# A count matrix kept as running sums in memory, with the subtraction moved from GpSimd to the pass that reads it

## The chip, the cores and the metric

The kernel runs on one core of a Trainium2 chip. The metric is the device time of one execution in microseconds (us). Three runs of the kernel before took 6745.81, 6745.83 and 6747.96 us; the median is 6745.83 us.

## The reference

Four graph layers follow each other on 3125 nodes with 128 features and 50000 edges; all work is in 32-bit floats at the interfaces. The change touches the second layer's input and its averaging. The second layer averages, for each source node, the features of the nodes that its edges lead to, and the third layer uses the same edges summed the other way round:

```python
# second layer
neigh_sum = segment_sum(user_states[edge_dst], edge_src, num_segments=n)
counts = segment_sum(ones(E), edge_src, num_segments=n)
neigh_mean = neigh_sum / maximum(counts, 1.0)[:, None]
neigh_msg = where(counts[:, None] > 0, neigh_mean @ W_neigh.T + b_neigh, 0)
x = layernorm(x + relu(x @ W_self.T + b_self + neigh_msg))
# third layer, three rounds
agg = segment_sum(m[src], dst, num_segments=n)
```

The kernel does both sums as dense matrix products with a matrix of edge counts: entry (d, s) says how many edges lead from s to d. The edges are sorted by destination.

## The kernel before

Nodes are padded to 3200, which makes 25 tiles (`NT`) of 128 nodes. The count matrix is so 3200 x 3200 in float32: 25 row blocks of 128 rows (destinations), each 1600 KB.

**Building the count matrix (`adjacency`).** The edges stand in 416 tiles (`T`) of up to 128 edges, and each edge tile belongs to one row block; the first row blocks have many edge tiles, the last few. For an edge tile, VectorE (DVE) makes two one-hot matrices in float16, `hot_d` (128 x 128, L1582) and `hot_s` (128 x 3200, L1583), in a ring of four. TensorE (PE) multiplies them with seven matmuls, one for each bank of PSUM (six of 512 columns and one of 128, L1601), and adds on top of what the banks hold. PSUM is never cleared between row blocks: after a row block it holds the running sum over all edge tiles so far. At the end of each row block ScalarE (ACT) copies the running sum into `cum` in two instructions, 2048 and 1152 columns (L1616, L1617), and PE may not go on with a bank of one half before that half is copied (`s_cum`, two semaphores, L1600). GpSimd (POOL) then subtracts the running sum of the row block before (L1569), and SP's queue stores the difference as a row block of `adjacency` (L1623). PE works in batches of 16 edge tiles: at the start of each, its sequencer loads 16 tile numbers into registers (L1592).

**Averaging (`neighbours`, called by `sage`).** It reads the 25 row blocks again (SP's queue, L1675, a ring of three), multiplies each with the node features into banks 0 to 6 (L1689), transposes its 25 pieces of 128 x 128 with PE (L1692) into bank 7, and copies the transposes out, ACT and DVE in turn (L1708, L1719). Since there is one bank for the transposes, each group of four waits until the group before is copied out (`taken`). The transposed row block `flip` is stored in `adjacency_t` in pieces of 128 floats (L1670), and DVE sums it over its rows (L1721) and adds that to the degrees (L1722). SP's queue asks for the next row block, then stores a finished one. The third layer reads `adjacency_t` later.

The stages stand behind each other with a barrier between them; each engine's instructions run in the order in which they are written.

Of the kernel before, what the change touches and what calls it, by code (L numbers as in the profile page):

```python
# [16 lines left out]
P = 128  # L17
# [1509 lines left out]
    link(dve.tensor_copy(parts[2], rest))  # L1527


def adjacency(nc, k, order, adj):  # L1530

    s = k.s
    T, NT, NP = s.T, s.NT, s.NP
    RING, BATCH = 4, 16
    half = 4 * 512
    rows = adj.rearrange("(t p) c -> t p c", p=P)
    with ExitStack() as ctx:
        def sb(n, shape, dt):
            return ctx.enter_context(nc.sbuf_tensor(f"adj_{n}", shape, dt))
# [1 line left out]
        def sem(n):  # L1541
# [8 lines left out]
        row = sb("row", [P, 2, NP], F32)  # L1550
        s_wide, s_hot, s_zero, s_tile, s_row, s_d = (sem(n) for n in (
            "s_wide", "s_hot", "s_zero", "s_tile", "s_row", "s_d"))
        s_cum = [sem(f"s_cum{h}") for h in range(2)]
        s_st = [sem(f"s_st{h}") for h in range(2)]
        acc = flat(k.psum[:, :, :])
        with nc.Block() as block:
            @block.gpsimd
            def _(pool):
                pool.iota(wide[:, :], [[1, NP]], base=-(NP // 2), channel_multiplier=0,
                          allow_small_or_imprecise_dtypes=True).then_inc(s_wide, 1)  # L1560
                for j in range(NT):
                    for h in range(2):
                        pool.wait_ge(s_cum[h], j + 2)
                    if j >= 2:
                        pool.wait_ge(s_st[j % 2], 16 * (j // 2))
                    if j == 0:
                        pool.tensor_copy(row[:, 0, :], cum[:, 0, :]).then_inc(s_row, 1)
                    else:
# [16 lines left out]
            @block.tensor  # L1585
            def _(pe):
                free(pe, s_tile, by=RING)
                pe.wait_ge(s_zero, 1)
                for b in range(7):
                    pe.matmul(k.psum[:, b, :], zero[:, 0:P], zero[:, :], start=True, stop=False, skip_group_check=True)  # L1590
                with pe.Fori(0, T // BATCH) as i:
                    _, node_tile = nc.values_load_multi_w_load_instructions(  # L1592
                        order.tile[0:1, ds(i * BATCH, BATCH)], engines=(mybir.EngineType.PE,), min_val=0, max_val=NT - 1)
                    for u in range(BATCH):
                        q = u % RING
                        pe.wait_ge(s_hot, i * BATCH + (u + 1))
                        for b in range(7):
                            a, n = b * 512, min(512, NP - b * 512)
                            if b in (0, 4):
                                pe.wait_ge(s_cum[b // 4], node_tile[u] + 1)  # L1600
                            last = pe.matmul(k.psum[:, b, 0:n], hot_d[:, q, :], hot_s[:, q, a:a + n],  # L1601
                                             start=False, stop=False, skip_group_check=True)
                        last.then_inc(s_tile, 1)

            @block.scalar
            def _(act):
                free(act, *s_cum)
                for j in range(NT):
# [5 lines left out]
                    if j >= 2:  # L1614
                        act.wait_ge(s_row, j - 1)
                    act.activation(cum[:, j % 3, 0:half], acc[:, 0:half], ACT.Copy).then_inc(s_cum[0], 1)  # L1616
                    act.activation(cum[:, j % 3, half:NP], acc[:, half:NP], ACT.Copy).then_inc(s_cum[1], 1)  # L1617

            @block.sync
            def _(sp):  # L1620
                for j in range(NT):
                    sp.wait_ge(s_row, j + 1)
                    sp.dma_start(rows[j], row[:, j % 2, :]).then_inc(s_st[j % 2], 16)  # L1623
                sp.wait_ge(s_st[0], 16 * ((NT + 1) // 2))
                sp.wait_ge(s_st[1], 16 * (NT // 2))


def columns_of(NP):

    return [(b, b * 512, min(512, NP - b * 512)) for b in range(-(-NP // 512))]  # L1630


def neighbours(nc, k, X, adj, adj_t, total, degree):

    s = k.s
    NT, NP = s.NT, s.NP
    RING = 3
    rows = adj.rearrange("(t p) c -> t p c", p=P)
    rows_t = adj_t.rearrange("(t p) c -> p t c", p=P)
    parts = columns_of(NP)  # L1640
    C = len(parts)
    with ExitStack() as ctx:
        def sb(n, shape, dt):
            return ctx.enter_context(nc.sbuf_tensor(f"nb_{n}", shape, dt))
# [1 line left out]
        def sem(n):  # L1646
            return ctx.enter_context(signal(nc, f"nb_{n}"))

        a = sb("a", [P, RING, NP], F32)
        flip = sb("flip", [P, 2, NT, P], F32)  # L1650
        part = sb("part", [P, NT], F32)
        s_in = [sem(f"s_in{q}") for q in range(RING)]
        s_st = [sem(f"s_st{h}") for h in range(2)]
        s_tr, s_act, s_dve, s_d = (sem(n) for n in ("s_tr", "s_act", "s_dve", "s_d"))

        def taken(eng, group):

            by_act, by_dve = (group + 1) // 2, group // 2
            if by_act:
                eng.wait_ge(s_act, by_act)  # L1660
            if by_dve:
                eng.wait_ge(s_dve, by_dve)

        with nc.Block() as block:
            @block.sync
            def _(sp):
                def store(j):
                    taken(sp, (j + 1) * C)
                    with nc.allow_non_contiguous_dma("blocks of the transpose"):
                        sp.dma_start(rows_t[:, :, j * P:(j + 1) * P], flip[:, j % 2, :, :]).then_inc(s_st[j % 2], 16)  # L1670

                for j in range(NT):
                    if j >= RING:
                        sp.wait_ge(s_tr, C * (j - RING + 1))
                    sp.dma_start(a[:, j % RING, :], rows[j]).then_inc(s_in[j % RING], 16)  # L1675
                    if j >= RING:
                        store(j - RING)
                for j in range(NT - RING, NT):
                    store(j)
                sp.wait_ge(s_st[0], 16 * ((NT + 1) // 2))  # L1680
                sp.wait_ge(s_st[1], 16 * (NT // 2))

            @block.tensor
            def _(pe):
                for j in range(NT):
                    q = j % RING
                    pe.wait_ge(s_in[q], 16 * (j // RING + 1))
                    for b, at, n in parts:
                        pe.matmul(k.psum[:, b, 0:n], X[:, j, :], a[:, q, at:at + n], start=j == 0, stop=j == NT - 1)  # L1689
                        taken(pe, j * C + b)  # L1690
                        for u in range(n // P):
                            last = pe.transpose(k.psum[:, 7, u * P:(u + 1) * P], a[:, q, at + u * P:at + (u + 1) * P],  # L1692
                                                k.ident[:, :])
                        last.then_inc(s_tr, 1)

            def empty(eng, j, b, at, n, copy):
                if j >= 2:
                    eng.wait_ge(s_st[j % 2], 16 * (j // 2))
                    eng.wait_ge(s_d, 2 * (j - 1))
                eng.wait_ge(s_tr, j * C + b + 1)  # L1700
                return copy(flip[:, j % 2, at // P:(at + n) // P, :], k.psum[:, 7, 0:n].rearrange("p (a b) -> p a b", b=P))

            @block.scalar
            def _(act):
                for j in range(NT):
                    for b, at, n in parts:
                        if (j * C + b) % 2 == 0:
                            empty(act, j, b, at, n, lambda d, x: act.activation(d, x, ACT.Copy)).then_inc(s_act, 1)  # L1708
                act.wait_ge(s_tr, NT * C)
                act.activation(total[:, 0:4 * 512], flat(k.psum[:, 0:4, :]), ACT.Copy)  # L1710

            @block.vector
            def _(dve):
                c = Chain(dve, s_d)
                dve.memset(degree[:, :], 0.0)
                for j in range(NT):
                    for b, at, n in parts:
                        if (j * C + b) % 2 == 1:
                            empty(dve, j, b, at, n, lambda d, x: dve.tensor_copy(d, x)).then_inc(s_dve, 1)  # L1719
                    taken(dve, (j + 1) * C)  # L1720
                    c.link(dve.tensor_reduce(part[:, :], flip[:, j % 2, :, :], AX.X, ALU.add))  # L1721
                    c.link(dve.tensor_tensor(degree[:, :], degree[:, :], part[:, :], ALU.add))  # L1722
                dve.wait_ge(s_tr, NT * C)
                dve.tensor_copy(total[:, 4 * 512:NP], flat(k.psum[:, 4:7, :])[:, 0:NP - 4 * 512])


def sage(nc, k, X, W, adj, adj_t):
# [434 lines left out]
```

## Time and profile before

| | |
|---|---|
| median of three runs | 6745.83 us |
| profiled execution: its own time | 6756.53 us |
| its span, first to last instruction | 6754.6 us |
| building the count matrix | about 674 to 1518 us of the span |
| averaging | about 3918 to 4250 us of the span |
| granted TensorE clock, mean | 0.709 of full speed |

The trace has for each instruction its start, its length, how long its engine had been idle before it and whose signal ended that idle time. A stage's time is read from where its last wait ends.

### The profile page before, as it was taken

How to read it: one execution, taken by the hardware profiler on the slowest of the kernel's cores; microseconds unless marked ns; L12 is line 12 of the kernel's file. 1: busy time of each engine (PE TensorE's matmuls, PEld its weight loads, DVE VectorE, ACT ScalarE, POOL GpSimd, SP SyncE). 2: the span in 40 equal slices, each digit the busy share in tenths (PEclk: the TensorE clock that was granted, in tenths of full speed). 3: DMA queues.
4: the chain of work that ended last, by engine and by line, in shares of the span. 5: the costliest groups of instructions: out<-in, count | busy, mean ns of one | idle time of the engine just before them, and what ended most of it. 6: DMA issues, size and time to landing. Idle time of an engine off the chain costs nothing. (4 is left out here: it accounts for less than half of the span.)

```text
span 6754.6 us, 115472 instructions
## 1 busy us (share of the span) xinstructions
PE 4903.4 (73%) x29014; PEld 3241.7 (48%) x29015; DVE 4372.8 (65%) x9646; ACT 1347.6 (20%) x3284; POOL 2253.8 (33%) x1798
## 2 busy tenths in 40 slices
PE   3685887766777775778888567499846888838886
PEld 1253433323366664336666333354535666527775
DVE  8978777764477776448777644411255777846666
ACT  3610001110122221013222111100012222212222
POOL 1500012230076660017665000000007676527773
PEclk7955989888855556885555689799975666655555
DMA  0003001111444440134444068266404443323332
GB/s 4 0 0 162 10 39 49 68 78 46 159 149 130 132 128 15 48 149 146 132 133 124 8 204 256 92 233 243 179 24 146 116 123 113 90 52 105 108 106 61
DMA packets 353880, 702.31 MB, mean 104 GB/s; under 512 B 54924, under 2 KB 263661, under 8 KB 330989
## 3 DMA queue, kind: packets, MB, share of 16 engines
q1 hardware_dynamic: 280301, 506.60, 21.7%
q0 software_dynamic: 73216, 192.01, 11.1%
q14 instruction: 274, 2.24, 0.1%
q8 instruction: 89, 1.46, 0.1%
HBM read 530.23 MB, written 168.19 MB: 103 GB/s over the span
## 5 line engine op out<-in xcount | busy, mean ns | idle before, releaser
L1017 POOL DMA_INDIRECT g_e_got<-relation_table,g_e_idx x832 | 907.8, 1091 | 1283.6 <-ACT g_e_idx L939 1062.6
L1017 POOL DMA_INDIRECT ga_e_got<-gat_table,ga_e_idx x416 | 565.0, 1358 | 1596.8 <-ACT ga_e_idx L939 1480.2
L1601 PE MATMUL psum<-adj_hot_s,adj_hot_d 128*128 128x512 f16 (+1 forms) x2912 | 648.6, 387 | 182.7 <-issue 81.9
L1017 POOL DMA_INDIRECT gb_e_got<-gat_table,gb_e_idx x416 | 473.2, 1137 | 326.1 <-ACT gb_e_idx L939 211.2
L1601 PEld LDWEIGHTS psum<-adj_hot_s,adj_hot_d 128*128 128x128 f16 x2912 | 282.9, 105 | 548.9 <-issue 240.2
L1111 PE MATMUL psum<-g_e_wtd,g_e_hot 128*128 128x136 f32 x1664 | 450.8, 443 | 49.4 <-DVE g_e_wtd L1252 37.4
L1583 DVE TENSOR_SCALAR adj_hot_s<-adj_wide,adj_node 128x3200 f16<-128x3200 f16 x416 | 434.8, 1045 | 0.0
L1099 PE MATMUL psum<-g_e_peaks,g_e_hot_p 128*128 x2496 | 309.1, 183 | 156.8 <-DVE g_e_diff L1245 99.1
L1111 PEld LDWEIGHTS psum<-g_e_wtd,g_e_hot 128*128 128x128 f32 x1664 | 374.4, 313 | 93.6 <-issue 51.2
L1059 PE MATMUL psum<-g_q,g_e_hot_q 128*128 x2496 | 342.1, 291 | 93.0 <-issue 67.6
L1826 PE MATMUL psum<-ggn_adj_buf,ggn_M 128*128 128x512 f32 (+1 forms) x1050 | 403.7, 547 | 2.5 <-PEq L636 2.5
L1582 DVE TENSOR_SCALAR adj_hot_d<-iota,by_dst_local 128x128 f16<-128x128 f16 x416 | 236.0, 567 | 203.8 <-PE psum L1601 170.7
L1099 PEld LDWEIGHTS psum<-g_e_peaks,g_e_hot_p 128*128 128x128 bf16 x2496 | 247.7, 104 | 232.5 <-issue 177.0
L1111 PE MATMUL psum<-ga_e_wtd,ga_e_hot 128*128 128x260 f32 x832 | 350.4, 594 | 9.0 <-DVE ga_e_wtd L1252 3.8
L1569 POOL TENSOR_TENSOR adj_row<-adj_cum 128x3200 f32<-128x3200 f32 x24 | 166.3, 6930 | 535.8 <-ACT adj_cum L1617 509.0
L1059 PEld LDWEIGHTS psum<-g_q,g_e_hot_q 128*128 128x128 bf16 x2496 | 263.2, 109 | 163.1 <-issue 105.0
L1267 DVE TENSOR_TENSOR g_acc<-g_acc,psum 128x136 f32 x832 | 241.7, 290 | 84.2 <-PE psum L1111 30.0
L1826 PEld LDWEIGHTS psum<-ggn_adj_buf,ggn_M 128*128 128x128 f32 x1050 | 188.0, 190 | 218.2 <-issue 218.2
L1111 PEld LDWEIGHTS psum<-ga_e_wtd,ga_e_hot 128*128 128x128 f32 x832 | 234.8, 299 | 86.6 <-DVE ga_h L1267 17.5
L1841 DVE COPY ggn_a_t<-psum 128x512 f32<-128x512 f32 x9 | 6.2, 692 | 400.0 <-PE psum L1826 400.0
L1156 DVE TENSOR_TENSOR g_e_prod<-g_e_got,psum 128x512 f32<-128x512 f32 x208 | 142.5, 685 | 162.2 <-issue 105.3
L1111 PE MATMUL psum<-gb_e_wtd,gb_e_hot 128*128 128x129 f32 x832 | 221.6, 445 | 24.7 <-DVE gb_e_wtd L1252 17.8
(516 smaller groups left out, 9471.9 us busy)
## 6 DMA issues: line engine op xcount, KB each, us to landing
ggn_adj_buf<-adjacency_t SPq DMA_DIRECT2D x75, 1600.0 KB, 7.2
relation_table<-g_tab_out SPq DMA_DIRECT2D x50, 1024.0 KB, 3.8
adjacency<-adj_row SPq DMA_DIRECT2D x25, 1600.0 KB, 5.2
nb_a<-adjacency SPq DMA_DIRECT2D x25, 1600.0 KB, 7.3
adjacency_t<-nb_flip SPq DMA_DIRECT2D x25, 1600.0 KB, 11.6
g_e_hot_q<-by_dst_gather SPq DMA_DIRECT2D x208, 128.0 KB, 2.3
g_e_hot<-by_dst_scatter SPq DMA_DIRECT2D x52, 512.0 KB
g_e_hot_p<-by_dst_gather SPq DMA_DIRECT2D x208, 128.0 KB, 2.1
```

The lines of the kernel that those rows point to most:

```text
L1017: pool.indirect_dma_start(got[:, q, u, :], None, table[:, :], bass.IndirectOffsetOnAxis(ap=idx[:, q, u:u + 1], axis=0)).then_inc(s_got[q], 16)
L1059: last = pe.matmul(k.psum[:, Q_BANK + q % 2, u * qw:(u + 1) * qw], hot_q[:, q, u * P:(u + 1) * P], queries[:, part, ds(tiles[u] * qw, qw)] ...
L1099: last = pe.matmul(k.psum[:, PEAK_BANK, u * heads:(u + 1) * heads], hot_p[:, q, u * P:(u + 1) * P], peaks3[:, part, ds(tiles[u] * heads, h ...
L1111: pe.matmul(k.psum[:, SUM_BANK + u, 0:FW], hot[:, b, q * GRP + u, :], wtd[:, q, u, :], start=True, stop=True).then_inc(s_sum[u], 1)
L1156: dve.tensor_tensor(pr, got[:, q, :, 0:D], ps, ALU.mult).then_inc(s_used[q], 1)
L1267: dve.tensor_tensor(to, to, k.psum[:, SUM_BANK + u, 0:FW], ALU.add).then_inc(s_acc[u], 1)
L1569: pool.tensor_tensor(row[:, j % 2, :], cum[:, j % 3, :], cum[:, (j - 1) % 3, :], ALU.subtract).then_inc(s_row, 1)
L1582: dve.tensor_scalar(hot_d[:, q, :], k.iota16[:, 0:P], order.local[:, t], None, ALU.is_equal)
L1583: dve.tensor_scalar(hot_s[:, q, :], wide[:, :], node[:, t], None, ALU.is_equal).then_inc(s_hot, 1)
L1601: last = pe.matmul(k.psum[:, b, 0:n], hot_d[:, q, :], hot_s[:, q, a:a + n], start=False, stop=False, skip_group_check=True)
L1826: pe.matmul(k.psum[:, b, 0:n], M[:, j, :], stream.buf[:, q, at:at + n], start=j == 0, stop=j == NT - 1).then_inc(stream.s_used, 1)
L1841: dve.tensor_copy(out_t[:, at:at + n], k.psum[:, b, 0:n])
```

## The change

POOL no longer subtracts: `adjacency` stores ACT's running sums as they are, from a ring of three, and ACT copies bank by bank with a semaphore for each bank, on which PE waits before each of its seven matmuls.

`neighbours` reads the running sums, and DVE subtracts the block before from each. It runs over the matrix twice, first over the left 2048 columns (`side` 0, banks 0 to 3), then over the right 1152 (banks 4 to 6), each time through all 25 row blocks: 50 steps where there were 25. The other side's banks take the transposes, so that four (then three) groups can be under way; ACT alone copies them out. DVE subtracts step i, then sums the degrees of step i - 2.

```diff
@@ adjacency: POOL, PE, ACT, SP
-                for j in range(NT):
-                    for h in range(2):
-                        pool.wait_ge(s_cum[h], j + 2)
...
-                        pool.tensor_tensor(row[:, j % 2, :], cum[:, j % 3, :], cum[:, (j - 1) % 3, :],
-                                           ALU.subtract).then_inc(s_row, 1)
...
-                            if b in (0, 4):
-                                pe.wait_ge(s_cum[b // 4], node_tile[u] + 1)
-                            last = pe.matmul(k.psum[:, b, 0:n], hot_d[:, q, :], hot_s[:, q, a:a + n],
+                        for b, at, n in parts:
+                            pe.wait_ge(s_cum[b], node_tile[u] + 1)
+                            last = pe.matmul(k.psum[:, b, 0:n], hot_d[:, q, :], hot_s[:, q, at:at + n],
...
-                    if j >= 2:
-                        act.wait_ge(s_row, j - 1)
-                    act.activation(cum[:, j % 3, 0:half], acc[:, 0:half], ACT.Copy).then_inc(s_cum[0], 1)
-                    act.activation(cum[:, j % 3, half:NP], acc[:, half:NP], ACT.Copy).then_inc(s_cum[1], 1)
+                    if j >= 3:
+                        act.wait_ge(s_st[j % 3], 16 * (j // 3))
+                    for b, at, n in parts:
+                        act.activation(cum[:, j % 3, at:at + n], k.psum[:, b, 0:n], ACT.Copy).then_inc(s_cum[b], 1)
...
-                    sp.wait_ge(s_row, j + 1)
-                    sp.dma_start(rows[j], row[:, j % 2, :]).then_inc(s_st[j % 2], 16)
+                    for b, at, n in parts:
+                        sp.wait_ge(s_cum[b], j + 2)
+                    sp.dma_start(rows[j], cum[:, j % 3, :]).then_inc(s_st[j % 3], 16)
@@ neighbours: SP
+                for i, (side, j) in enumerate(steps_of):
+                    at, n, q = sides[side][0][1], width(i), i % (RING + 1)
+                    if i >= RING + 1:
+                        sp.wait_ge(s_a, i - RING + 1)
+                    sp.dma_start(cum[:, q, 0:n], rows[j][:, at:at + n]).then_inc(s_in[q], 16)
+                    if i >= RING:
+                        store(i - RING)
@@ neighbours: DVE
+                    dve.wait_ge(s_in[q], 16 * (i // (RING + 1) + 1))
+                    if i >= 2:
+                        dve.wait_ge(s_tr, ends(i - 2))
+                    if j == 0:
+                        dve.tensor_copy(a[:, i % 2, 0:n], cum[:, q, 0:n]).then_inc(s_a, 1)
+                    else:
+                        dve.tensor_tensor(a[:, i % 2, 0:n], cum[:, q, 0:n], cum[:, (i - 1) % (RING + 1), 0:n],
+                                          ALU.subtract).then_inc(s_a, 1)
+                    if i >= 2:
+                        degrees(i - 2)
@@ neighbours: PE
+                    if g == before[side, j]:
+                        pe.wait_ge(s_a, i + 1)
+                    if side == 1 and j == 0:
+                        pe.wait_ge(s_act, before[1, 0])
+                    at -= sides[side][0][1]
+                    pe.matmul(k.psum[:, b, 0:n], X[:, j, :], a[:, i % 2, at:at + n], start=j == 0, stop=j == NT - 1)
+                    if j >= 1:
+                        pe.wait_ge(s_act, g - len(sides[side]) + 1)
+                    elif side == 1:
+                        pe.wait_ge(s_total, 1)
+                    for u in range(n // P):
+                        last = pe.transpose(k.psum[:, bank_of(g), u * P:(u + 1) * P],
+                                            a[:, i % 2, at + u * P:at + (u + 1) * P], k.ident[:, :])
@@ neighbours: ACT
+                    if i >= 2 and g == before[side, j]:
+                        act.wait_ge(s_st[i % 2], 16 * (i // 2))
+                        act.wait_ge(s_d, 2 * (i - 1) + 1)
+                    act.wait_ge(s_tr, g + 1)
+                    act.activation(flip[:, i % 2, at // P:(at + n) // P, :],
+                                   k.psum[:, bank_of(g), 0:n].rearrange("p (a b) -> p a b", b=P), ACT.Copy).then_inc(s_act, 1)
```

The order of instructions on POOL from the end of the stage before `adjacency` to its own end, as a piece of the difference (L70 clears semaphores between stages):

```order
-L1557 UNCONDITIONAL_BRANCH
-L1559 IOTA adj_wide 128x3200
-L1567 COPY adj_row<-adj_cum 128x3200
-L1569 TENSOR_TENSOR adj_row<-adj_cum 128x3200 x24
-L1556 UNCONDITIONAL_BRANCH
-L70 ISA x45
+L1559 UNCONDITIONAL_BRANCH
+L1561 IOTA adj_wide 128x3200
+L1558 UNCONDITIONAL_BRANCH
+L70 ISA x50
```

The copy and the 24 subtractions are gone from POOL; it has nothing to do in this stage after the first instruction.

The order on DVE at the start of `neighbours`, in the kernel before (`nb_flip` is the transposed row block, `sage_cnt` the degrees):

```order
L1712 UNCONDITIONAL_BRANCH
L1715 MEMSET sage_cnt 128x25
L1719 COPY nb_flip<-psum 128x512 x3
L1721 TENSOR_REDUCE nb_part<-nb_flip 128x25
L1722 TENSOR_TENSOR sage_cnt<-sage_cnt,nb_part 128x25
L1719 COPY nb_flip<-psum 128x512 x3
L1719 COPY nb_flip<-psum 128x128
```

The same place in the changed kernel (`nb_cum` holds running sums as loaded, `nb_a` the counts):

```order
L1683 UNCONDITIONAL_BRANCH
L1686 MEMSET sage_cnt 128x25
L1701 COPY nb_a<-nb_cum 128x2048
L1703 TENSOR_TENSOR nb_a<-nb_cum 128x2048 x2
L1692 TENSOR_REDUCE nb_part<-nb_flip 128x16
L1693 TENSOR_TENSOR sage_cnt<-sage_cnt,nb_part 128x16
L1703 TENSOR_TENSOR nb_a<-nb_cum 128x2048
```

The copies out of PSUM have left DVE; a subtraction stands ahead of each sum of degrees, and the sum belongs to the step two before.

## Rows read from the trace of the kernel before

**Rows 1.** Page, part 5: line, engine, operation, count | busy us, mean ns | idle before.

```profile
L1601 PEld LDWEIGHTS psum<-adj_hot_s,adj_hot_d 128*128 128x128 f16 x2912 | 282.9, 105 | 548.9 <-issue 240.2
```

**Rows 2.** Windows in the building stage: us, busy time and (count) of each engine, clock, DMA.

```profile
706.00:724.00 18.00, 18.00 (x95) 8.55 (x93) 16.25 (x28) 0.00 (x0) 0.00 (x0) 1.00 0.00 0
674.00:805.00 131.00, 115.52 (x567) 53.16 (x567) 101.07 (x169) 0.28 (x1) 0.00 (x0) 0.96 0.00 0
805.00:1503.00 698.00, 533.12 (x2345) 229.75 (x2345) 524.33 (x664) 69.47 (x49) 162.26 (x24) 0.89 0.13 56
```

**Rows 3.** Waits in 660 to 1525 us: who, for whom, us, times, longest.

```profile
PE psum L1601 <- issue: 81.9, 22, 7.0
...
PE psum L1601 <- DVE adj_hot_s L1583: 52.6, 20, 3.4
```

**Rows 4.** Timeline around one row block's end: start, us, engine [idle before <-releaser].

```profile
832.16 23.21 PE L1601 MATMUL psum<-adj_hot_s,adj_hot_d 128*128 128x512 f16 x112 [2.85 <-issue]
...
862.85 1.88 ACT L1616 ACTIVATE adj_cum<-psum 128x2048 f32<-128x2048 f32 x1 [55.24 <-PE psum L1601]
...
864.63 1.12 ACT L1617 ACTIVATE adj_cum<-psum 128x1152 f32<-128x1152 f32 x1
...
864.79 7.40 PE L1601 MATMUL psum<-adj_hot_s,adj_hot_d 128*128 128x512 f16 x28 [1.97 <-ACT adj_cum L1616]
...
865.91 6.94 POOL L1569 TENSOR_TENSOR adj_row<-adj_cum 128x3200 f32<-128x3200 f32 x1 [55.29 <-ACT adj_cum L1617]
...
867.09 5.81 DVE L1582 TENSOR_SCALAR adj_hot_d<-iota,by_dst_local 128x128 f16<-128x128 f16 x1 [2.92 <-PE psum L1601]
...
872.82 1.04 DVE L1583 TENSOR_SCALAR adj_hot_s<-adj_wide,adj_node 128x3200 f16<-128x3200 f16 x1
...
873.94 1.04 DVE L1583 TENSOR_SCALAR adj_hot_s<-adj_wide,adj_node 128x3200 f16<-128x3200 f16 x1
...
873.99 6.22 PE L1601 MATMUL psum<-adj_hot_s,adj_hot_d 128*128 128x512 f16 x31 [1.80 <-DVE adj_hot_s L1583]
```

**Rows 5.** Timeline at the building stage's end, as in rows 4.

```profile
1504.60 1.12 ACT L1617 ACTIVATE adj_cum<-psum 128x1152 f32<-128x1152 f32 x1
...
1512.80 0.32 SPq L1623 DMA_DIRECT2D adjacency<-adj_row  x1
```

**Rows 6.** One window over the averaging, columns as in rows 2.

```profile
3924.00:4243.00 319.00, 245.41 (x975) 126.27 (x975) 143.77 (x136) 48.63 (x89) 0.00 (x0) 0.93 0.80 246
```

**Rows 7.** Waits in the averaging, 3900 to 4260 us, as in rows 3.

```profile
PE psum L1692 <- DVE nb_flip L1719: 62.8, 38, 2.9
```

```profile
SPq L1675 <- PE psum L1692: 269.5, 22, 16.6
```

**Rows 8.** All instructions on nb_flip: ns min/median/max, starts; last line its store's landing.

```profile
L1708 ACT ACTIVATE nb_flip<-psum x88: 277/597/598, 3927.4 to 4242.5; 128x512 f32<-128x512 f32 x75, 128x128 f32<-128x128 f32 x13
...
L1721 DVE TENSOR_REDUCE nb_part<-nb_flip x25: 3487/3487/3489, 3936.0 to 4242.8; 128x25 f32<-128x3200 f32 x25
...
DMA to landing us min/median/max: 7.1/11.6/12.7
```

**Rows 9.** The same for nb_a: how long its load takes to land.

```profile
DMA to landing us min/median/max: 6.6/7.3/13.4
```

**Rows 10.** Timeline in the averaging: its first loads, one bank's work, its end.

```profile
3917.83 18.21 SPq L1675 DMA_DIRECT2D nb_a<-adjacency  x4
...
3974.60 1.02 PE L1689 MATMUL psum<-nb_a,X 128*128 128x512 f32 x2
...
3975.89 1.02 PE L1689 MATMUL psum<-nb_a,X 128*128 128x512 f32 x2
```

```profile
4242.79 0.36 SPq L1670 DMA_DIRECT2D adjacency_t<-nb_flip  x1
...
4250.25 0.35 SPq L1323 DMA_DIRECT2D sage_w<-in_L_gnn_W_self  x1
```

**Rows 11.** One subtraction-like instruction elsewhere: ns min/median/max, start, form.

```profile
L2137 DVE TENSOR_TENSOR X<-X x1: 3493/3493/3493, 3895.3 to 3895.3; 128x3200 f32<-128x3200 f32 x1
```

More of the change, by code:

```diff
@@ L1534, in adjacency @@
     RING, BATCH = 4, 16
-    half = 4 * 512
-    rows = adj.rearrange("(t p) c -> t p c", p=P)
+    rows = counts.rearrange("(t p) c -> t p c", p=P)
+    parts = columns_of(NP)
     with ExitStack() as ctx:
@@ L1637, in neighbours @@
     RING = 3
-    rows = adj.rearrange("(t p) c -> t p c", p=P)
+    rows = counts.rearrange("(t p) c -> t p c", p=P)
     rows_t = adj_t.rearrange("(t p) c -> p t c", p=P)
-    parts = columns_of(NP)
-    C = len(parts)
+    sides = (columns_of(NP)[:4], columns_of(NP)[4:])
+    groups = [(side, j, b, at, n) for side in range(2) for j in range(NT) for b, at, n in sides[side]]
+    before = {(side, j): i for i, (side, j, b, _, _) in reversed(list(enumerate(groups))) if b == sides[side][0][0]}
+    WB = 4 * 512
     with ExitStack() as ctx:
@@ L1666, in _, with store @@
             def _(sp):
-                def store(j):
-                    taken(sp, (j + 1) * C)
+                def store(i):
+                    side, j = steps_of[i]
+                    at, n = sides[side][0][1], width(i)
+                    sp.wait_ge(s_act, ends(i))
                     with nc.allow_non_contiguous_dma("blocks of the transpose"):
[L1670 to L1710, printed above, removed]
+                        sp.dma_start(rows_t[:, at // P:(at + n) // P, j * P:(j + 1) * P],
+                                     flip[:, i % 2, 0:n // P, :]).then_inc(s_st[i % 2], 16)
@@ L1712, in _ @@
+                sp.wait_ge(s_st[1], 16 * NT)
             @block.vector
@@ L1714, in _ @@
                 c = Chain(dve, s_d)
[L1715 to L1722, printed above, removed]
@@ new lines, in _ @@
+                degrees(2 * NT - 2)
+                degrees(2 * NT - 1)
+                dve.wait_ge(s_tr, len(groups))
+                dve.tensor_copy(total[:, WB:NP], flat(k.psum[:, 4:7, :])[:, 0:NP - WB])
+            @block.tensor
+            def _(pe):
+                for g, (side, j, b, at, n) in enumerate(groups):
+                    i = side * NT + j
+                    if g == before[side, j]:
[11 more added lines that the diff above has]
+                                            a[:, i % 2, at + u * P:at + (u + 1) * P], k.ident[:, :])
+                    last.then_inc(s_tr, 1)
@@ new lines, in _ @@
+            @block.scalar
+            def _(act):
+                for g, (side, j, b, at, n) in enumerate(groups):
+                    i = side * NT + j
+                    at -= sides[side][0][1]
+                    if i >= 2 and g == before[side, j]:
[4 more added lines that the diff above has]
+                                   k.psum[:, bank_of(g), 0:n].rearrange("p (a b) -> p a b", b=P), ACT.Copy).then_inc(s_act, 1)
+                    if g == before[1, 0] - 1:
+                        act.activation(total[:, 0:WB], flat(k.psum[:, 0:4, :]), ACT.Copy).then_inc(s_total, 1)
```

66 lines of the change are left out of this document (35 added, 31 removed).

## The prediction

> **What bounds the kernel now.** I read the page first, then the two stages that the change touches, each in its own windows and waits; the rest of the program keeps its instructions.
>
> Building the count matrix is PE's stage, and its undisturbed pace stands in the first window: in 18 us PE began 93 weight loads, 93 / 7 = 13.3 edge tiles, 1.35 us each, at full granted clock [rows 2]. Streaming 3200 columns at the 2.4 GHz level takes 3200 / 2400 = 1.333 us, so nothing else costs much inside a tile. Before the first row block ends, 567 matmuls = 81 tiles take 131 us, 1.62 us each; what is added there is the batch starts, idle 2.85 us each [rows 4], and a clock of 0.96. After it, 2345 / 7 = 335 tiles take 698 us, 2.08 us each, at 0.89 [rows 2]. At the first pace they would take 335 x 131 / 81 = 542 us. So **156 us** hang on the 24 row block ends inside that stretch.
>
> The timeline around one end shows how. ACT begins its copies at 862.85; PE idles 1.97 us for the first, and the second ends at 864.63 + 1.12 = 865.75, 2.90 us after ACT's start [rows 4]. Three more matmuls (0.48 us at full clock) finish the tile, so it takes 2.90 + 0.05 + 0.48 = 3.43 us instead of 1.35: 2.1 us x 24 = 50 us. Then POOL subtracts for 6.94 us from 865.91, and DVE's small one-hot, begun at 867.09, ends only with POOL, 5.81 us later; PE uses up the ring and idles 1.80 us for `hot_s` [rows 4]. Such waits sum to 52.6 us, and "issue" waits to 81.9 us in 22 pieces [rows 3]; the plain batch start is 2.85, so 81.9 - 22 x 2.85 = 19 us of them are the same stall run into a batch start. That is 71 us. The remaining 156 - 50 - 71 = 35 us go with the lower clock, less batch starts that stalls now hide.
>
> Averaging lasts from 3917.83 to 4250.25, 332.4 us [rows 10]. Here PE waits for the one bank of transposes: 62.8 us for DVE in 38 pieces up to 2.9 us, because the sum of degrees (3.49 us) stands ahead of a copy [rows 7, 8], and shorter ones for every group. Loads wait for PE (269.5 us on SP's queue [rows 7]), not PE for loads; but the DMA engines already have a share of 0.80 at 246 GB/s [rows 6], so they are next.
>
> **The change part by part.**
>
> *POOL's subtraction in the building stage goes.* No instruction takes its place there, so DVE's one-hots run through: 1.12 us per tile with its ring empty (872.82 to 873.94 [rows 4]) against PE's 1.35. The 71 us of PE idle time vanish, but up to three batch starts that a stall hid come back: 26 batches, one at the start, 22 "issue" waits seen, 3 x 2.85 = 9 us. Net 62.
>
> *ACT copies bank by bank.* The copies' lengths stand in the averaging: 597 ns for 512 columns, 277 for 128 [rows 8]; in a row the next begins 0.10 us before the last ends (862.85 + 1.88 against 864.63 [rows 4]). Seven end 6 x 0.50 + 0.28 = 3.28 us after the start, where two ended after 2.90. PE starts after 0.6 us instead of 1.9 and follows ACT bank by bank, and finishes its tile at about 3.28 + 0.05 + 0.05 = 3.4 us, as before: 24 x 0.03, say 1 us gained. ACT is otherwise idle; the copies' later end is in this sum.
>
> *The clock.* Each idle time of PE at an end falls from 1.97 us to about 0.65 followed by six of 0.3; their sum stays. The 35 us can stay or go; no row shows PE paced like this. Bounds 0 and 35 + 9 (the 9 taken off above were net in the 156), and I take the middle. By the Trainium skill's page "TensorE: Matmul & The Clock Gate", section "A second HAM failure mode: psum-queue depth-cycling", a PE that idles briefly between groups while it cycles through PSUM banks keeps losing its clock. By that rule the clock term would be zero; here it is a rival below.
>
> Together: between 1 + 62 = 63 and 156 - 49 = 107 us; I take 85.
>
> *Seven waits per edge tile instead of two.* 5 x 416 = 2080 waits more. Of the 1.35 us, 0.02 are not streaming [rows 2], and they hold three waits already, so one that is already met costs at most 0.006 us: 0 to 13 us; I take 0, since they ride on weight loads that run beside matmuls.
>
> *The stage's end.* Now the last store is issued at 1512.80, 7.08 us after ACT's last copy ends at 1505.72 [rows 5], because POOL subtracts in between. This goes, and ACT ends 0.4 later: 6.7 us. The ring of three stores in place of two adds no wait: row blocks end 698 / 24 = 29 us apart on the mean [rows 2].
>
> Building stage: 85 + 6.7 = **92 us** (70 to 114).
>
> *Averaging: PE.* With a free bank, a group takes the pace seen where no wait lies between: 3974.60 to 3975.89, 1.29 us for matmul and four transposes [rows 10]. A row block is 6.25 groups, 8.1 us; now it is (4242.79 - 3924.4) / 25 = 12.7, with 3924.4 = 3917.83 + 6.6 for the first load [rows 9, 10].
>
> *Averaging: DVE.* The subtraction is priced by an addition of two blocks of 128x3200, 3493 ns [rows 11]; cut in two it costs one more start, say 0.15 us, as does the sum of degrees (3487 [rows 8]). 2 x 3.65 and about 0.7 for the additions and links is 8.0 us per row block, behind PE's by a hair. In a step of the right side it is 1.4 + 1.4 + 0.4 = 3.2 against PE's 2.3 groups, 2.9. A subtraction that waits for its load holds up the sum of degrees behind it, for which ACT waits before it overwrites `flip`; that sum belongs to two steps back, so a step of slack lies between.
>
> *Averaging: ACT.* All copies: 6 x 0.6 + 0.28 = 3.9 us per row block. Hidden.
>
> *Averaging: DMA.* The bytes stay: 2 x 1.638 MB per row block. At share 1 the mix would move 246 / 0.80 = 307 GB/s [rows 6]: 10.7 us. From below: three loads asked for at once land from 6.6 to 13.4 us after issue, at least 3.4 each, so a load's fixed part is at most 3.2; a store behind a load lands after 11.6 [rows 8, 9], so the pair works at least 8.4. DMA is therefore the new bound, 8.4 to 10.7; I take 10.0, nearer the rate measured over the whole mix.
>
> *Two halves.* Twice as many transfers of about half the size, same queue, four loads ahead. One more beginning lies inside: before the right side PE waits for the last copy and for ACT's copy of the first 2048 sums (an instruction of 1.9 us like L1616 [rows 4]), 2.6 us. First load 0.64 of 3.4 + 3.2 = 5.4, first copy 1.2; last store 0.36 of it, about 4.2 instead of 7.5 (4242.79 to 4250.25 [rows 10]). Fixed parts together 13.4.
>
> Averaging: 25 x 10.0 + 13.4 = 263 us, **69 us** less (52 to 109).
>
> *Seven semaphores more* to clear on POOL between stages: priced at nothing, no row times them.
>
> **Sum.** 92 + 69 = 161 us. From the profiled execution's 6756.5 us that leaves 6595.5; it lies 10.7 above the median of the runs shown, 6745.83, so against these 6745.8 - 161 = **6585 us**. With all bounds: 70 + 52 - 13 = 109 to 114 + 109 = 223 less, 6523 to 6637.
>
> **The rivals.**
>
> *The clock falls at every row block end as now.* For it: the idle time at an end stays the same in sum. Against it: every long single idle time there goes. Then building gains 63 + 6.7 = 70: 6746 - 70 - 69 = 6607. The section of the Trainium skill named above speaks for this one. Chance 0.28.
>
> *The halves expose the fixed part of transfers.* For it: a load's 3.2 us are paid twice per row block and each store's landing frees one of two `flip` buffers. Against it: loads asked for at once land 3.4 apart, so the fixed part overlaps, and four are asked for ahead. If one more is exposed per row block, 25 x 3.2 = 80 us: averaging 11 slower, 6746 - 92 + 11 = 6665. By the Trainium skill's page "SBUF — State Buffer", section 'The DMA setup-cost knee (why "@ 1 MiB" ≠ asymptote)', each transfer pays about 2 us that its size does not change; by an estimate from it 25 x 2 = 50 us would be exposed. Chance 0.07.
>
> *Slower: the added waits on PE.* If a wait keeps a weight load from running beside the matmul before it, each costs the load's 105 ns [rows 1]: 2080 x 0.105 = 218 us, 6585 + 218 = 6803. It decides from 161 / 2080 = 0.077 us per wait. Against it: the pace of 1.35 us with three waits inside. Chance 0.04.
>
> *More than the sum:* PE's 8.1 us per row block reached and the clock full as well, 6523 and below. Chance 0.07.
>
> **How the numbers follow.** The forecast itself has 0.54, and lies with the first rival inside 6523 to 6637. Range 6525 to 6650: it leaves out the halves' rival, the slower one and the last, 0.18. A measurement of this kernel can tell about 0.2%, 13 us, from no change. All cases but the waits are faster by more: faster 0.95, the same 0.01, slower 0.04.
>
> **What the changed profile would show.** Right: DVE's `hot_d` at 0.25 us throughout and no PE wait for `hot_s`; a window after the first row block near 1.7 us per tile; a clock above 0.89 there; a store within 0.1 us of ACT's last copy; in the averaging about 10 us per row block, a DMA share over 0.9, and PE's waits for copies replaced by waits for DVE's subtraction that itself waits for loads. Wrong: PE gaps inside undisturbed tiles; a DMA share that stays near 0.80 with all engines waiting, which would be latency; or DVE over 90% busy there, which would be the subtraction's own cost.

## The result, and the profile after

The changed kernel takes **6597.25 us** (median of four runs, 6592.89 to 6599.52), the kernel before 6745.82 beside it: ratio **0.978** (95% interval 0.9764 to 0.9797), 148.6 us less. 6585 was predicted, in a range of 6525 to 6650. The spans of the profiled executions, 6754.6 and 6597.7 us, are 156.9 apart. By stage, each between two marks that are the same in both kernels (the averaging's 338.9 and 265.5 us reach to the first instruction on the next weights; to the load of these it is 332.4 and 258.7):

| us | before | after | gain | predicted |
|---|---|---|---|---|
| building the count matrix | 853.4 | 764.8 | 88.6 | 92 |
| averaging | 338.9 | 265.5 | 73.4 | 69 |
| first layer (unchanged code) | 2366.5 | 2363.3 | 3.2 | 0 |
| fourth layer, first loop (unchanged) | 952.4 | 976.9 | -24.5 | 0 |
| fourth layer, second loop (unchanged) | 705.1 | 688.8 | 16.3 | 0 |

The other stages differ by 2 us at most.

**Building.** Windows over the undisturbed beginning and over equal work, from ACT's first copy at the first row block's end to its first copy at the last one (columns as in [rows 2]):

```profile
674.00:805.00 131.00, 115.61 (x568) 53.27 (x568) 101.12 (x167) 0.78 (x2) 0.00 (x0) 0.96 0.00 0
804.22:1420.50 616.28, 508.13 (x2345) 221.69 (x2345) 403.73 (x664) 77.16 (x169) 0.00 (x0) 0.94 0.15 64
```

The beginning is as before. The same 2345 matmuls took 698 us before [rows 2] and take 616 now: 1.84 us per tile where 2.08 was seen, and 1.83 followed from the sum (613 us). The sign "near 1.7" contradicted that sum and did not come. The same waits as in [rows 3], in 660 to 1420 us:

```profile
PE psum L1591 <- issue: 95.2, 25, 7.6
PEld psum L1591 <- ACT adj_cum L1607: 69.1, 138, 1.3
PE psum L1591 <- ACT adj_cum L1607: 15.9, 23, 0.7
PE psum L1591 <- DVE adj_hot_s L1575: 3.2, 1, 3.2
```

PE's waits for `hot_s` are gone (52.6 to 3.2), but "issue", the batch starts, has grown from 81.9 to 95.2. The timeline at the same row block's end as in [rows 4]:

```profile
862.12 3.21 ACT L1607 ACTIVATE adj_cum<-psum 128x512 f32<-128x512 f32 x7 [54.69 <-PE psum L1591]
862.23 0.25 DVE L1574 TENSOR_SCALAR adj_hot_d<-iota,by_dst_local 128x128 f16<-128x128 f16 x1 [1.45 <-PE psum L1591]
862.39 1.05 DVE L1575 TENSOR_SCALAR adj_hot_s<-adj_wide,adj_node 128x3200 f16<-128x3200 f16 x1
862.77 9.49 PE L1591 MATMUL psum<-adj_hot_s,adj_hot_d 128*128 128x512 f16 x32 [0.69 <-ACT adj_cum L1607]
865.43 0.32 SPq L1614 DMA_DIRECT2D adjacency<-adj_cum  x1
```

`hot_d` takes 0.25 us (254 ns on the mean in the page) where it was held for 5.81; seven copies take 3.21 us (3.28 was worked out), PE idles 0.69 us for the first of them instead of 1.97, and the store follows the last copy by 0.1 us. At the stage's end the last store is issued at 1423.80, its last copy having begun at 1423.4; from the last copy's end to the next stage 10.4 us pass where 17.5 did, 7.1 us of gain for the 6.7 predicted.

**Averaging.** One window, and the waits in 3815 to 4095 us, beside [rows 6, 7]:

```profile
3832.00:4080.00 248.00, 221.15 (x975) 125.03 (x975) 182.17 (x147) 86.16 (x176) 0.00 (x0) 0.98 1.03 319
```

```profile
ACT nb_flip L1740 <- DMA adjacency_t<-nb_flip: 144.3, 45, 5.7
...
DVE nb_a L1703 <- DMA nb_cum<-adjacency: 49.0, 39, 3.5
...
PE psum L1721 <- DVE nb_a L1703: 20.1, 26, 1.5
```

The DMA share went from 0.80 to full and the rate from 246 to 319 GB/s; PE is busy 221 of 248 us, DVE 182. What is waited for is DMA: ACT for a store to free `flip` (144.3 us), DVE for a load (49.0), PE for DVE's subtraction (20.1). The longest of them, ACT's, was not among the signs that the prediction named. The subtraction itself (`nb_a`), and the beginning and end of the stage:

```profile
L1703 DVE TENSOR_TENSOR nb_a<-nb_cum x48: 1357/1826/2294, 3832.9 to 4075.2; 128x2048 f32<-128x2048 f32 x24, 128x1152 f32<-128x1152 f32 x24
```

```profile
3825.38 1.28 SPq L1675 DMA_DIRECT2D nb_cum<-adjacency  x3
...
4084.14 0.35 SPq L1323 DMA_DIRECT2D sage_w<-in_L_gnn_W_self  x1
```

2294 + 1357 ns is the 3.65 us worked out for one row block, and 3825.4 to 4084.1 is 258.7 us where 263 was predicted, and 332.4 measured before.

### The profile page after: what moved, and what is told of

Same layout as the page of the kernel before. It is cut to its first block and busy times, and to the rows that moved or that the text cites. A ratio compares the mean times of both kernels' runs of the same rounds, so it can differ in the third digit from the quotient of the medians.

```text
span 6597.7 us, 115475 instructions
## 1 busy us (share of the span) xinstructions
PE 4854.3 (74%) x29014; PEld 3230.1 (49%) x29015; DVE 4296.6 (65%) x9659; ACT 1391.3 (21%) x3496; POOL 2071.8 (31%) x1773
## 5 line engine op out<-in xcount | busy, mean ns | idle before, releaser
L1591 PE MATMUL psum<-adj_hot_s,adj_hot_d 128*128 128x512 f16 (+1 forms) x2912 | 623.6, 370 | 125.8 <-issue 95.2
L1574 DVE TENSOR_SCALAR adj_hot_d<-iota,by_dst_local 128x128 f16<-128x128 f16 x416 | 105.8, 254 | 242.7 <-PE psum L1591 194.7
L1607 ACT ACTIVATE adj_cum<-psum 128x512 f32<-128x512 f32 (+1 forms) x175 | 80.4, 573 | 812.5 <-PE psum L1591 812.5
```

The source lines that it names most:

```text
L1574: dve.tensor_scalar(hot_d[:, q, :], k.iota16[:, 0:P], order.local[:, t], None, ALU.is_equal)
L1607: act.activation(cum[:, j % 3, at:at + n], k.psum[:, b, 0:n], ACT.Copy).then_inc(s_cum[b], 1)
```

## The experiments

Ratios are to the kernel before in runs beside it. Stage lengths are read from each profiled execution.

**1. ACT's two copies put back (e1).** In the changed kernel:

```diff
-                            pe.wait_ge(s_cum[b], node_tile[u] + 1)
+                            if b in (0, 4):
+                                pe.wait_ge(s_cum[b // 4], node_tile[u] + 1)
...
+                    act.activation(cum[:, j % 3, 0:half], acc[:, 0:half], ACT.Copy).then_inc(s_cum[0], 1)
+                    act.activation(cum[:, j % 3, half:NP], acc[:, half:NP], ACT.Copy).then_inc(s_cum[1], 1)
```

> The changed kernel with ACT's copies of the running sum again in two instructions (2048 and 1152 columns) and PE again waiting for two semaphores; POOL stays without the subtraction. Theory (POOL's hold on DVE was the building stage's loss, and the bank-by-bank release only helps the clock): the stage keeps at least its 62 us from the stall and its 6.7 us at the end, the granted clock after the first row block falls from 0.94 to between 0.89 and 0.94, time 6600 to 6620 us. Rival that release bank by bank does not touch the clock: 6597 +- 5 us, clock stays 0.94. Rival that the added waits on PE cost something: faster than the changed kernel, 6584 to 6592 us.

6616.26 us, 0.9807 (0.9791 to 0.9824); building 775.3. The window over the same 2345 matmuls:

```profile
804.60:1431.42 626.82, 507.14 (x2345) 224.08 (x2345) 403.70 (x664) 69.56 (x48) 0.00 (x0) 0.91 0.15 63
```

Copying bank by bank is worth 10.5 us between these two executions (616.3 against 626.8); the changed kernel's building took 610.4 and 613.8 us over the same matmuls in experiments 3 and 12, so 10 to 16 is what can be said. The added waits, which this kernel doesn't have, show no cost: in the undisturbed beginning, ahead of any copy, 568 matmuls with seven waits a tile ran in the 131 us that 567 took with two. To tell clock from waiting, I sorted the times from one matmul's start to the next. With 512 columns they are 0.213 us at the 2.4 GHz level and 0.427 at the 1.2 GHz level; the latter occur 279 times before, 183 times here and 109 times in the changed kernel. What each stretch lost against 335 tiles at full pace (about 455 us), in us:

| | at row block ends | other stalls over 0.9 | slower pace elsewhere |
|---|---|---|---|
| before | 53 | 117 | 70 |
| two copies | 52 | 72 | 47 |
| changed kernel | 51 | 78 | 33 |

So an end costs the same either way, as predicted; the gain is that PE runs fewer matmuls at the lower level, 14 us, less 6 given back at the batch starts.

**2. The new averaging alone (e2):** the building of before; the averaging reads true counts, and PE multiplies the loaded blocks without a subtraction.

```diff
-                    pe.matmul(k.psum[:, b, 0:n], X[:, j, :], a[:, i % 2, at:at + n], start=j == 0, stop=j == NT - 1)
+                    pe.matmul(k.psum[:, b, 0:n], X[:, j, :], cum[:, i % (RING + 1), at:at + n], start=j == 0, stop=j == NT - 1)
```

> The building stage of the kernel before (POOL subtracts, counts are stored) with the averaging of the changed kernel, which then needs no subtraction: PE reads the loaded blocks, DVE only sums degrees. Theory (DMA engines bound the new averaging, DVE's subtraction is hidden): averaging takes 259 +- 6 us as in the changed kernel, building 844 us as before, time 6746 - 73 = 6673 us, 6660 to 6682. Rival (the subtraction lies on the path): averaging down to PE's pace, 25 x 8.1 + 13 = 216 us, time about 6630 us.

6702.86 us, 0.9927 (0.9911 to 0.9944): a miss in total. The averaging took 262.3, where the changed kernel took 265.5 with the subtraction, so DVE's subtraction is hidden as predicted. But the fourth layer's second loop, the same code, took 729.8 instead of 705.1. Experiments 5 and 9 to 12 follow that up.

**3. The new building alone (e3):** the averaging of before on the running sums, with nothing subtracted.

```diff
-                    sp.wait_ge(s_row, j + 1)
-                    sp.dma_start(rows[j], row[:, j % 2, :]).then_inc(s_st[j % 2], 16)
+                    for b, at, n in parts:
+                        sp.wait_ge(s_cum[b], j + 2)
+                    sp.dma_start(rows[j], cum[:, j % 3, :]).then_inc(s_st[j % 3], 16)
```

> The building stage of the changed kernel with the averaging of the kernel before, without any subtraction, so that the layers behind it work on running sums instead of counts; only its time is meant. Theory (the two parts add up): building 755 us, averaging 332 us, time 6746 - 89 = 6657 us, 6645 to 6668. Rival (the parts share something, a clock or a transfer): the gains of this run and of the averaging alone do not add up to 149 us within 15.

6669.65 us, 0.9887 (0.9871 to 0.9904): building 758.9, averaging 338.0, and the first layer 6.4 us longer. Against the kernel before in the same runs (6748.58) the building gives 79 us alone and the averaging 46. That is 125 in sum where the changed kernel gave 148.6, so the totals miss by more than the 15 us of the expectation. By stages the parts do add up: building 758.9 alone and 764.8 together, averaging 262.3 alone and 265.5 together. The missing 24 us lie in code that is the same, above all the 25 us that the second loop took in experiment 2. That these two numbers come so close is partly chance, for the first layer took 6.4 us more here and the two loops 8 us more in the changed kernel.

**4. Three `flip` buffers (e4):**

```diff
-        flip = sb("flip", [P, 2, WB // P, P], F32)
+        flip = sb("flip", [P, 3, WB // P, P], F32)
```

> The changed kernel with three buffers for the transposed half row blocks instead of two, so that ACT waits for the landing of the store three steps back. Theory (the DMA engines' throughput bounds the averaging): ACT's waits for stores shrink from 144 us, other waits grow by as much, averaging stays 259 us, time 6597 +- 6 us. Rival (the latency of a store with two buffers bounds it): averaging falls towards PE's pace, 216 us, time down to 6555 us.

6600.63 us, 0.9782 (0.9765 to 0.9798). ACT's waits for stores, 144.3 us with two buffers, are replaced by waits for PE, and DVE's for loads stay. Waits of this kernel in 3815 to 4095 us:

```profile
ACT nb_flip L1740 <- PE psum L1727: 154.8, 149, 13.9
...
DVE nb_a L1703 <- DMA nb_cum<-adjacency: 45.7, 38, 3.2
...
ACT nb_flip L1740 <- DMA adjacency_t<-nb_flip: 2.1, 1, 2.1
```

The averaging took 258.0 where kernels with the same two buffers took 260.7 to 265.9, and the total is the same. The largest wait of a stage can go and next to nothing comes of it: another wait on the same transfers takes its place.

**5. VectorE's code moved (e5):** the kernel before with 13 one-column memsets.

```diff
+            for c in range(13):
+                dve.memset(spare[:, c:c + 1], 0.0)
```

> The kernel before with 13 instructions of one column each added on DVE at the end of the second layer, about 1 us, so that its instructions from there on stand 13 places later, where they stand in the changed kernel; nothing else differs. Theory (the fourth layer's two loops take another time in the changed kernel only because DVE's instructions stand elsewhere in its program): first loop 952 to 977 us, second 705 to 689 us, as in the changed kernel, time 8 to 13 us above the kernel before. Rival (the difference comes from buffers or signals of the changed averaging): 952 and 705 us as before, time within 3 us of the kernel before.

6766.55 us, 1.0028 (1.0016 to 1.0039): 18 us more for 13 memsets that take 0.4 us together. The loops took 952.5 and 727.9: not the pair of the changed kernel, so the theory in this form is wrong, and not that of before either.

**6. Batches of four on PE (e6):**

```diff
-    RING, BATCH = 4, 16
+    RING, BATCH = 4, 4
```

> The changed kernel with edge tiles in batches of 4 instead of 16 on PE: 104 loads of 4 tile numbers instead of 26 of 16. Theory (a batch start idles PE because reading its 16 tile numbers into registers takes 2.85 us longer than the matmuls already queued): reading four takes about a quarter as long and lies beside queued matmuls, so the 25 waits of 2.85 us go and the clock that falls after them comes back, building stage 755 to about 670 us, time about 6512 us, 6500 to 6535. Rival (each start has a fixed cost that shows 104 times): building stage 755 us or longer, time 6597 us or more.

6514.29 us, 0.9648 (0.9632 to 0.9665); building 669.4, 95 us less than in the changed kernel. Window over the same 2345 matmuls, and its waits in 660 to 1345 us:

```profile
785.37:1325.27 539.90, 490.74 (x2345) 216.87 (x2345) 403.73 (x664) 77.16 (x168) 0.00 (x0) 0.98 0.17 73
```

```profile
PE psum L1591 <- DVE adj_hot_s L1575: 17.7, 15, 2.8
...
PE psum L1591 <- issue: 5.8, 6, 1.0
```

The batch starts shrink from 95.2 us to 5.8; the lower clock level's intervals fall from 109 to 39 with them, and what is left to wait for is DVE.

**7. Two row blocks side by side in a store (e7),** so that a piece written to memory has 256 floats instead of 128 at the same number of bytes:

```diff
-        flip = sb("flip", [P, 2, WB // P, P], F32)
+        flip = sb("flip", [P, 2, WB // P, 2 * P], F32)
...
-                        sp.dma_start(rows_t[:, at // P:(at + n) // P, j * P:(j + 1) * P],
+                        sp.dma_start(rows_t[:, at // P:(at + n) // P, j * P:j * P + m],
```

> The changed kernel with the transposes of two neighbouring row blocks side by side in one buffer, so that a store writes pieces of 256 floats instead of 128, half as many. Bytes, matmuls and copies stay. Theory (DMA engines' time bounds the averaging, and part of it is per piece): averaging between 220 and 250 us, time 6560 to 6588 us. Rival (the bound is the bytes alone): averaging stays 259 us, time 6597 us. Rival (holding a buffer for two steps exposes the store's landing): averaging slower than 265 us.

6585.07 us, 0.9754 (0.9738 to 0.9771); averaging 239.8.

**8. Stores of a quarter (e8):**

```diff
-                        sp.dma_start(rows_t[:, at // P:(at + n) // P, j * P:(j + 1) * P],
-                                     flip[:, i % 2, 0:n // P, :]).then_inc(s_st[i % 2], 16)
+                        sp.dma_start(rows_t[:, at // P:at // P + n // P // 4, j * P:(j + 1) * P],
+                                     flip[:, i % 2, 0:n // P // 4, :]).then_inc(s_st[i % 2], 16)
```

> The changed kernel, but the averaging stores only the first quarter of each transposed half row block, and the third layer reads the matrix of running sums instead; only its time is meant, and the bytes it leaves out are about 37% of what the averaging moves. Theory (the DMA engines bound the averaging): it falls from 259 us to PE's and DVE's pace, 8.1 to 8.6 us per row block, 25 x 8.4 + 13 = 223 us, ACT's waits for stores all but vanish, time about 6561 us. Rival (the handshake of PE, ACT and DVE bounds it, and the DMA share is only a sign of packets waiting): averaging stays at 250 us or more.

6566.22 us, 0.9723 (0.9707 to 0.9739); averaging 223.0. One window in the averaging, of the kernel with wide stores and of this one:

```profile
3835.00:4020.00 185.00, 175.77 (x808) 104.17 (x809) 151.35 (x115) 79.69 (x141) 0.00 (x0) 0.99 1.00 359
```

```profile
3835.00:4020.00 185.00, 182.42 (x857) 110.14 (x858) 162.82 (x126) 84.64 (x152) 0.00 (x0) 0.99 0.76 242
```

With longer pieces DMA stays full but moves 359 GB/s instead of 319, and the stage is 26 us shorter; with fewer bytes DMA is at 0.76 and PE is busy 182.4 of 185 us. So the DMA engines' work set the averaging's time, and the next bound is PE, 43 us below. Part of that work is cost per piece: in the packets of the two traces a piece of 512 bytes took 27 ns on its DMA engine and one of 1024 bytes 49, which is 15 us less per engine for the whole matrix. The rest of the gain stands in the loads, whose packets of 8192 bytes took 339 ns on the mean instead of 422; why is not shown. The number of stores halved along with the number of pieces, and no run separates the two.

**9 to 11. Both together (e9, the edits of 6 and 7), and the same with 13 and with 26 memsets (e10, e11, as in experiment 5).**

> The changed kernel with TensorE's register batches of 4 and with two row blocks per averaged tile, both edits together. Theory: they lie in different stages, so the gains add: building 669 us (from 764.8), averaging 240 us (from 265.5), the later layers as in the changed kernel, 6494 to 6502 us in all. Rival: the two share something (a queue's backlog at the stage's border, loops of the fourth layer that move with the code), and the time is 6510 us or more.

> The kernel with both edits, and 13 memsets of one column on VectorE at the end of the second layer, whose own work is under 2 us. Theory: the place of VectorE's code sets the two loops of the fourth layer; their sum, about 1672 us without the memsets, changes by more than 10 us one way or the other, and every stage ahead of them stays as it was. Rival: the loops don't depend on that place, and the sum stays within 4 us.

> As the kernel with 13 memsets, but with 26. Theory: the place of VectorE's code sets the two loops of the fourth layer; their sum takes another value again, or returns to that without memsets if the pattern repeats over so short a distance. Rival: the loops don't depend on that place, and the sum is within 4 us of 1672 us.

6484.12 us (0.9612, 0.9599 to 0.9626), **6409.59** (0.9499, 0.9485 to 0.9514) and 6463.64 (0.9583, 0.9568 to 0.9598). The gains of 6 and 7 add up (building 669.0, averaging 240.3), and the first of these kernels lies 10 us below the expected range. The three kernels differ by their memsets alone, their earlier stages agree within 5 us, and their first loop of the fourth layer took 979.5, 904.2 and 955.4.

**12. The changed kernel with 13 memsets (e12),** the edit of experiment 5 and nothing else:

> The changed kernel with nothing but 13 memsets of one column on VectorE at the end of the second layer. Theory: the place of VectorE's code alone sets how long its body stands at one instruction in each pass of the fourth layer's first loop; VectorE runs as many instructions ahead of that loop here as in the kernel with both edits and 13 memsets, so the loop takes 904 us as there instead of 976.9, the second loop 688, and the kernel 6524 us (6597 - 73; 6518 to 6532). Rival: the shorter loop came with the other two edits, on TensorE, ScalarE or the queue; then the loop stays within 30 us of 976.9 and the time is 6567 us or more.

6522.97 us, 0.9676 (0.966 to 0.9692): 74 us from 13 memsets, 73 of them in the first loop, which took 904.2 us; the second took 688.5. Where it comes from stands in DVE's timeline. One pass of the loop in the changed kernel, and the same instruction in this kernel:

```profile
5087.03 0.17 DVE L1158 TENSOR_TENSOR ga_e_prod<-ga_e_got,psum 128x16 f32<-128x16 f32 x1 [7.22 <-issue]
```

```profile
5077.63 0.17 DVE L1158 TENSOR_TENSOR ga_e_prod<-ga_e_got,psum 128x16 f32<-128x16 f32 x1 [0.24 <-issue]
```

DVE stands before this one instruction once in each of ten passes, waiting for nothing that the profile shows. The waits over that loop, in the changed kernel and in this one:

```profile
PE psum L1099 <- DVE ga_e_diff L1245: 74.6, 17, 6.9
DVE ga_e_prod L1158 <- issue: 71.3, 10, 7.4
```

```profile
PE psum L1099 <- DVE ga_e_diff L1245: 8.4, 6, 2.8
...
DVE ga_e_prod L1158 <- issue: 2.1, 10, 0.2
```

DVE loses 69 us less, and PE, which waits for it, 66. In the kernel before the row has 45.1 us, 26 less than in the changed kernel, whose loop is 24.5 us longer:

```profile
DVE ga_e_prod L1158 <- issue: 45.1, 10, 4.7
```

What comes in during these waits stands among the DMA packets. The profile has a kind of them that it calls instruction. Over the first loop, 4912 to 5888 us in the changed kernel and 4911 to 5815 in this one (queue and kind: packets, MB, share):

```profile
q14 instruction: 64, 0.52, 0.1%
```

```profile
q14 instruction: 14, 0.11, 0.0%
```

The 50 packets, of 8192 bytes each, are five for each of the ten passes. In each of the changed kernel's ten waits two of them begin, in each of the kernel before one; in this kernel, and in experiment 10, no packet of the queue comes in these passes at all, and no wait is left. So VectorE stands where instructions are fetched, and 13 instructions more decided here whether they are fetched again in each pass. The packets do not name their engine; that these are VectorE's is inferred from its waits and from the edit. The second loop has the same wait: 34.1 us before, with one such packet in each wait, and 69.2 in experiment 5, with two, where that loop took 23 us more.

## Why the prediction was right

The sign, the two stages, what bounds each of them afterwards and the size were right. Against the profiled execution the sum was 161 and 156.9 of span was gained; against the medians it was 161 and 148.6. The profiled execution of before lay 10.7 us above its median, and these lay in the building: the same code took 844.6 and 841.9 in experiments 2 and 5, not 853.4. So the building's gain on the median is nearer 80 than 88.6, and 92 was predicted. That it came so near is partly luck: the first two terms below were wrong in opposite directions.

- **POOL's hold on DVE** ("71 us vanish ... net 62"): the mechanism holds, the size was too high. Stalls away from the ends fell by 39 us (117 to 78), 45 with two copies. `hot_s` waits went as predicted, but the batch starts that remain cost 80.8 us in 20 pieces in the stretch, 4.0 each and not the 2.85 of a plain one. Eight of them, of 3.1 to 7.6 us, make up that difference; what they are stands below this list.
- **The clock** ("I take the middle", 22 of 0 to 44): mis-sized the other way, 37 us by the profiled executions (70 to 33). In experiments 2 and 5 the kernel before lost 59 to 61 in place of 70, which makes it 26 to 28.
- **Copies bank by bank** (1 us, and no cost elsewhere): at the ends 2 us. Its worth lies in the clock, which was left to the clock's term.
- **Seven waits in place of two** (0 of 0 to 13): nothing that shows, by the 568 matmuls against 567 in the undisturbed 131 us. The slower rival fell with that.
- **The stage's end** (6.7): 7.1.
- **The averaging** (69 of 52 to 109): 73.4. The new bound was DMA as forecast; 10.0 us per row block was taken, and from the first to the last store 4080.3 - 3839.5 = 240.8 us for 24 left and 25 right halves, 24 x 0.64 + 25 x 0.36 = 24.4 row blocks, are 9.9. DVE's subtraction is hidden (experiment 2).
- **Unchanged code** (taken as 0): the step that wasn't there. The fourth layer's loops together took 8 us more, and with 13 memsets they would have taken 73 less (experiment 12). No term and no rival priced that.

**The long batch starts** are the step of the prediction that failed in size: it priced every start as a plain one of 2.85 us, and eight of them cost 23 us more together. In just these eight the load of the tile numbers into registers took 1.4 to 3.3 us instead of 1.1, and in just these a row block's store was under way (one load began at 908.82 us and took 3.29; the store had been issued at 907.52 and landed at 912.7). All 26 loads, ns at least, median and at most:

```profile
L1584 PEldq TENSOR_LOAD <-by_dst_tile x26: 1102/1108/3293, 668.2 to 1388.7; - x26
```

The longer loads are 13 of the 23 us; the other 10 stand in four starts that follow directly on a row block's end. In the kernel before, three loads fell into a store, and these three were the long ones too: 3.6 of the 19 us that the prediction put down to POOL's hold. The store now goes out 7 us earlier after the copies, and what it would meet there was not asked. No run moved the store alone, so this cause rests on the coincidence, eight of eight and three of three. With loads of four tile numbers in place of 16 the building is 95 us shorter (experiment 6).

Of the rivals, *the clock falls as now* would have given 6607, and the measured time lies between it and the forecast. But its mechanism did not happen: the granted clock rose from 0.89 to 0.94, and matmuls at the lower level fell from 279 to 109. By the Trainium skill's page "TensorE: Matmul & The Clock Gate", section "A second HAM failure mode: psum-queue depth-cycling", the short idle times between banks should have cost clock; here the kernel with a short wait for each bank had the higher clock (0.94 against 0.91 with one long wait). *The halves expose the fixed part of transfers* fell too: twice as many transfers, and the stage ran at a full DMA share. The fixed time of the Trainium skill's page "SBUF — State Buffer", section 'The DMA setup-cost knee (why "@ 1 MiB" ≠ asymptote)', was covered by the transfers queued behind; what cost time were the short pieces inside a store (experiment 7).

## What to carry to other kernels

Read a stall's cause from the engine that is late, then ask which stall comes next in the same place: here 32 of the 71 us that VectorE's hold had cost came back at the batch starts (9 of them foreseen), and removing those gave as much again as the whole change in that stage. When DMA is the bound, its waits move from one engine to another as buffers are added; here only fewer bytes or longer pieces shortened the stage by more than a few microseconds. And compare the stages that an edit doesn't touch as well: a gain can be hidden, or made up, by a loop that merely moved. Where an engine stands waiting for nothing that the profile shows, look for packets of the kind instruction in that time.

## What the runs showed of the hardware that was not expected

The first loop of the fourth layer took 952, 977 to 985, 904 or 955 us with the same code in it, and the second 688 to 705 or 728 to 730. The first loop's differences lie in front of one VectorE instruction in each pass: 4.67 us before it in the kernel before (at 5248.41), 7.22 in the changed kernel, 0.24 with 13 memsets added. Thirteen memsets ahead of the loops brought 74 us twice (experiments 10 and 12) and cost 18 us once (experiment 5). That the place of VectorE's code matters is shown by the kernels that differ in nothing else. In that time packets of instructions come in, in the first loop one in each wait of the kernel before (4.2 to 4.7 us) and two in each of the changed one (6.9 to 7.4), and where none come in the wait is gone. Which place is a good one is open.
